# GRU recurrence: the low half of r times h from one scan over triples, with the r gate held in SBUF

## The chip, the core and the metric

The kernel runs on one core of a Trainium2 chip. The core has a matrix engine (TensorE, rows PE for matmuls and PEld for weight loads), a vector engine (VectorE, DVE), an activation engine (ScalarE, ACT), a general engine (GpSimd, POOL) and a queue engine for transfers (SyncE, SP). Each works through its own list of instructions in order; one engine waits for another, or for an earlier instruction of its own, on a semaphore. The metric is the device time of one execution in microseconds, the lower the better.

## The reference, cut to what matters

The whole program is a chain of four layers (a GRU and three other conditioning blocks, each followed by a feed-forward or mixture block). The change lies in the first block, a GRU over 512 time steps of 8 sequences with 256 features:

```python
def step(h, inp):
    x_t, prop = inp
    comb = jnp.concatenate([x_t, h], axis=-1)
    z = jax.nn.sigmoid(comb @ Wz + bz)
    r = jax.nn.sigmoid(comb @ Wr + br)
    comb2 = jnp.concatenate([x_t, r * h], axis=-1)
    h_cand = jnp.tanh(comb2 @ Wh + bh)
    h_new = (1.0 - z) * h + z * h_cand
    h_next = jnp.where(prop, jnp.tanh(h_new @ Wp + bp), h_new)   # prop: every 4th step
    return (h_next, h_new)
...
x = x + _L0_ffn_ref(_L0_cond_ref(x, cond_1024, ...), ...)
```

Every step needs the one before it, so the 512 steps are one serial chain. In each, r times h must be known before the product with Wh can begin.

## The kernel before

**Layout.** The state h lies transposed: 128 partitions, and 16 columns (2 halves of the 256 features times 8 sequences). Numbers are f32, but the matmuls of the recurrence take f16. So each f32 operand is cut into two f16 parts, high and low (the low part is what the rounding of the high part lost). Weights are cut likewise into two parts.

**Loops.** `TURNS` = 32 turns of `STEPS` = 16 steps. Inside a turn the input's share of the gates already lies in PSUM; a step adds the share of h. Every fourth step (`CHUNK`) ends with the propagation `tanh(h_new @ Wp + bp)`, and the next step starts from its result, the entry.

**A step, engine by engine.** TensorE adds h to the r gate with `recur` (line 2012): eight small matmuls with the high part of h (two weight parts, two row halves, two column halves), then four with its low part. ScalarE takes r = tanh of that (line 888; the sigmoid is 0.5 + 0.5 tanh of half, and the halves are folded into weights). VectorE forms (1 + r) times h twice: line 1370 writes it rounded to f16 (`rhpart[:, 0]`, the high half), line 1371 writes it in f32 (`rfull`), and line 1373, after a wait for 1371, subtracts the one from the other and writes the low half (`rhpart[:, 1]`). TensorE meanwhile does the z gate, and then the candidate gate (line 2109 calls `recur`): eight matmuls with the high half of r times h once it is there, and four with the low half once that is there. VectorE prepares the mix (lines 1376 and 1378), ScalarE takes the tanh of the candidate (line 894), and VectorE's scans make the new h: line 1385 in f16, line 1386 in f32 into `hist`, a part of the buffer that the trace calls GB. Line 1388 makes the low part of h, and line 1390 its negative half (`h_half`) for the next step's mix. After a propagation `split_entry` (lines 1252 to 1256) does the same for the entry.

**What else VectorE does in the recurrence.** Two sorts of work are put behind a step's end by fixed tables, in VectorE's one queue: pieces of weights that are cut into high and low (line 1263, eight steps of a turn, steps 0 to 3, 9 to 11 and 13, in 24 turns), and the routing of finished blocks of tokens (lines 1279 to 1332, in the trace mostly as `r_all`), three instructions behind steps 4 to 7, 14 and 15, one behind steps 8 and 12, and the rest of a block behind step 0 of the turn after. Those of the routing depend on one another. Whatever is still in the queue stands ahead of line 1370 of the next step.

The order is held by waits on counted semaphores; the one that opens VectorE's part of a step is line 1366:

```python
dve.wait_ge(r_ready, n + 1)
```

Of the kernel before, what the change touches and what calls it, by code (L numbers as in the profile page):

```python
# [17 lines left out]
F16 = mybir.dt.float16  # L18
U32 = mybir.dt.uint32
ALU = mybir.AluOpType  # L20
ACT = mybir.ActivationFunctionType
AX_X = mybir.AxisListType.X

P = 128
B, T, D = 8, 512, 256
KD = D // P
# [6 lines left out]
HSCALE = 256.0  # L33
WSCALE = 256.0
GSCALE = HSCALE * WSCALE
# [30 lines left out]
def build_program(nc, t, out):  # L66
    ctx = ExitStack()
    with ctx:
        def sb(name, shape, dt=F32):
            return ctx.enter_context(nc.sbuf_tensor(name, shape, dt))  # L70
# [17 lines left out]
        banks = [ctx.enter_context(nc.psum_tensor(f"bank{i}", [P, 512], F32)) for i in range(8)]  # L88
# [174 lines left out]
        hist = GB[:, 8192 - STEPS * 2 * KD * B:8192].rearrange("p (s j) -> p s j", s=STEPS)  # L263
        odd = lambda x: x.rearrange("p (j two) -> p j two", two=2)[:, :, 1]
# [2 lines left out]
        entry_s = sb("entry_s", [P, KD * B])  # L267
        h_high = sb("h_high", [P, 2 * KD * B], F16)
        h_low = sb("h_low", [P, KD * B], F16)
        rhpart = sb("rhpart", [P, 2, KD * B], F16)  # L270
        rfull = sb("rfull", [P, KD * B])
        h_half = sb("h_half", [P, KD * B])
        mix_times = sb("mix_times", [P, 2 * KD * B])
        gate_r, gate_z, entry_psum = ([banks[i * 4 + g][:, 384:384 + KD * B] for i in range(2)] for g in (0, 1, 3))
        mix_plus = [banks[7 - i * 4][:, 448:448 + 2 * KD * B] for i in range(2)]


# [9 lines left out]
        r_ready, z_ready, c_ready, p_ready = (sem(f"{n}_ready") for n in "rzcp")  # L287
        rh_part, rest_ready = sem("rh_part"), sem("rest_ready")
        h_part, h_full = sem("h_part"), sem("h_full")
        e_part, e_full = sem("e_part"), sem("e_full")  # L290
        half_ready, mix_ready = sem("half_ready"), sem("mix_ready")
# [133 lines left out]
        wscale = lambda g: WSCALE / (2 if g == 2 else 1)  # L425
        X_QUARTER = 2 * 16
        G_LOADED = [j // 2 * 48 + (48 if j % 2 else 80) for j in range(NTILE)]
        V2_STORED, RH_REST = 16, T

        ysrc = yg[YFIRST:].rearrange("(c j s p) d -> p j c s d", c=2, j=NTILE, s=NSUB)  # L430
        made_logits = lambda j: NBLK + NTILE + (j + 1 if j < 2 else 2 * j - 1)
# [401 lines left out]
        def _(act):  # L833
# [13 lines left out]
            def gate_in(b, s):  # L847
                return b[:, 0:2 * STEPS * B].rearrange("p (m c) -> p m c", m=KD)[:, :, s * B:(s + 1) * B]

            def flat(x):  # L850
                return x[:].rearrange("p (k b) -> p k b", k=KD)
# [32 lines left out]
            def gru_turn(it, r_bank, z_bank, c_bank, p_bank):  # L884
                for s in range(STEPS):
                    n = it * STEPS + s + 1
                    act.wait_ge(r_psum, n)
                    nc.scalar.activation(flat(gate_r[it % 2]), gate_in(r_bank, s), ACT.Tanh, scale=0.5 / GSCALE).then_inc(r_ready, 1)  # L888
                    act.wait_ge(z_psum, n)
                    nc.scalar.activation(flat(gate_z[it % 2]), gate_in(z_bank, s), ACT.Tanh, scale=0.5 / GSCALE).then_inc(z_ready, 1)  # L890
                    act.wait_ge(c_psum, n)
# [28 lines left out]
            link = Link(act, ac)  # L920
# [207 lines left out]
            for g in range(3):  # L1128
                for m in range(KD):
                    first = nc.scalar.activation(gb0[:, g, m:m + 1], banks[6][:, g * KD + m:g * KD + m + 1], ACT.Identity,  # L1130
                                                 scale=0.5 if g < 2 else 1.0, bias=gb2[:, g, m:m + 1])
# [90 lines left out]
        def _(dve):  # L1222
            link = Link(dve, vc)
# [25 lines left out]
            def split_entry(n, src):  # L1249

                dve.wait_ge(p_ready, n)
                nc.vector.tensor_scalar(odd(h_high[:]), src, HSCALE, None, ALU.mult).then_inc(e_part, 1)
                dve.wait_ge(e_part, 2 * n - 1)
                nc.vector.scalar_tensor_tensor(h_low[:], src, HSCALE, odd(h_high[:]), ALU.mult, ALU.subtract).then_inc(e_part, 1)
                nc.vector.tensor_scalar(entry_s[:], src, HSCALE, None, ALU.mult).then_inc(e_full, 1)
                nc.vector.tensor_scalar(h_half[:], src, -0.5 * HSCALE, None, ALU.mult).then_inc(half_ready, 1)

# [86 lines left out]
            ROUTE_AT = {4: 3, 5: 3, 6: 3, 7: 3, 8: 1, 12: 1, 14: 3, 15: 3}  # L1344

            NP = STEPS // CHUNK
            split_entry(1, entry[:])
            dve.wait_ge(rw_loaded, 9 * 16)
            dve.wait_ge(prefer_ready, 2 * E + 7)
# [9 lines left out]
            for it in range(TURNS):  # L1359
                if it:  # L1360
                    routes.append(route_turn(it))
                for s in range(STEPS):
# [4 lines left out]
                    if s % CHUNK == 0:  # L1367

                        dve.wait_ge(e_full, n // CHUNK + 1)
                    nc.vector.scalar_tensor_tensor(rhpart[:, 0], gate_r[it % 2], 1.0, h, ALU.add, ALU.mult).then_inc(rh_part, 1)  # L1370
                    nc.vector.scalar_tensor_tensor(rfull[:], gate_r[it % 2], 1.0, h, ALU.add, ALU.mult).then_inc(rest_ready, 1)
                    dve.wait_ge(rest_ready, n + 1)
                    nc.vector.tensor_tensor(rhpart[:, 1], rfull[:], rhpart[:, 0], ALU.subtract).then_inc(rh_part, 1)

                    dve.wait_ge(z_ready, n + 1)
                    nc.vector.tensor_scalar(odd(mix_times[:]), gate_z[it % 2], 0.5 * HSCALE, 0.5 * HSCALE, ALU.mult, ALU.add)
                    dve.wait_ge(half_ready, n + 1)
                    nc.vector.scalar_tensor_tensor(odd(mix_plus[it % 2]), gate_z[it % 2], 1.0, h_half[:], ALU.subtract, ALU.mult
                                                   ).then_inc(mix_ready, 1)

# [6 lines left out]
                    dve.wait_ge(h_full, n + 1)  # L1387
                    nc.vector.tensor_tensor(h_low[:], odd(hist[:, s]), odd(h_high[:]), ALU.subtract).then_inc(h_part, 1)
                    if (s + 1) % CHUNK:
                        nc.vector.tensor_scalar(h_half[:], odd(hist[:, s]), -0.5, None, ALU.mult).then_inc(half_ready, 1)  # L1390
                    piece = pieces_of(it, s)
                    if piece is not None:
# [575 lines left out]
        def _(pe):  # L1968
# [121 lines left out]
            def gru_turn(it, gates, next_gates):  # L2090

                bias, inputs = projections((it + 1) & (TURNS - 1), *next_gates)
                own_bias, _ = projections(it, *gates)
                h_parts, rh_parts = (odd(h_high[:]), h_low[:]), (rhpart[:, 0], rhpart[:, 1])
                def entered(a, s):
                    pe.wait_ge(e_part, (it * NP + s // CHUNK) * 2 + a + 1)
                    if it and s == 0 and a == 0:
# [608 lines left out]
```

## Time and profile before

| | us |
|---|---|
| median of 3 runs | 2691.25 |
| lowest, highest | 2690.36, 2691.27 |
| the profiled execution | 2693.06 |
| its span, first to last instruction | 2691.3 |
| recurrence, about 28 to 1245 of the span | 1217 |

| engine | busy, us | share of the span |
|---|---|---|
| PE | 2454.4 | 91% |
| DVE | 1691.7 | 63% |
| ACT | 1124.9 | 42% |
| POOL | 428.0 | 16% |

The busy shares are averages over stages that differ. The recurrence is a serial chain, and the matmuls there are tiny (8 columns), so the 91% of PE says little about it: what counts is who waits for whom within one step. Times in the timeline are from the span's start. An instruction of VectorE can start while the one before it is still finishing, so the rows of one engine overlap.

### The profile page before, as it was taken

How to read it: one execution, taken by the hardware profiler on the slowest of the kernel's cores; microseconds unless marked ns; L12 is line 12 of the kernel's file. 1: busy time of each engine (PE TensorE's matmuls, PEld its weight loads, DVE VectorE, ACT ScalarE, POOL GpSimd, SP SyncE). 2: the span in 40 equal slices, each digit the busy share in tenths (PEclk: the TensorE clock that was granted, in tenths of full speed). 3: DMA queues.
4: the chain of work that ended last, by engine and by line, in shares of the span. 5: the costliest groups of instructions: out<-in, count | busy, mean ns of one | idle time of the engine just before them, and what ended most of it. 6: DMA issues, size and time to landing. Idle time of an engine off the chain costs nothing.

```text
span 2691.3 us, 79647 instructions
## 1 busy us (share of the span) xinstructions
PE 2454.4 (91%) x29990; PEld 1917.9 (71%) x29991; DVE 1691.7 (63%) x8081; ACT 1124.9 (42%) x3464; POOL 428.0 (16%) x487
## 2 busy tenths in 40 slices
PE   6999999999999999997999999799997998899987
PEld 5777777777777777776999999555575433388476
DVE  4666666666666666665555555566664598852565
ACT  2223333333333333223666666211353666543654
POOL 1001000000000000000111111133353000000444
PEclk9999999999999999999999999899997899999989
DMA  9925545211221211303777777421355442100124
GB/s 310 351 93 179 183 167 206 73 58 62 65 73 59 68 58 66 117 7 122 265 248 254 256 254 247 152 95 64 97 155 160 145 133 87 43 0 0 34 82 139
DMA packets 180680, 351.54 MB, mean 131 GB/s; under 512 B 34760, under 2 KB 108312, under 8 KB 168600
## 3 DMA queue, kind: packets, MB, share of 16 engines
q1 hardware_dynamic: 157944, 293.64, 33.0%
q0 software_dynamic: 20512, 51.93, 5.8%
q8 instruction: 200, 3.28, 0.5%
q10 hardware_dynamic: 1920, 1.84, 0.2%
q14 instruction: 104, 0.85, 0.1%
HBM read 194.97 MB, written 152.38 MB: 129 GB/s over the span
## 4 chain that ended last, share of the span: by engine, by line
PE 73%; DVE 15%; ACT 6%; issue 4%; DMA 2%; POOL 0%; SPq 0%; POOLq 0%; DVEq 0%; ACTq 0%
PE bank L2012 19%; PE bank L2187 8%; PE bank L2198 8%; PE bank L1999 7%; PE bank L2297 4%; DVE rhpart L1370 3%; PE bank L2569 3%; ACT bank L888 2%; PE bank L2351 2%; PE bank L2306 2%; PE bank L2365 2%; PE bank L2659 2%; DVE h_high L1385 2%; PE bank L2463 2%; PE bank L2446 2%
## 5 line engine op out<-in xcount | busy, mean ns | idle before, releaser
L2012 PE MATMUL bank<-h_high,WB 128*128 128x8 f16 x9216 | 417.5, 169 | 31.0 <-DVE h_high L1385 23.7
L2012 PEld LDWEIGHTS bank<-h_high,WB 128*128 128x128 f16 x9216 | 340.9, 105 | 115.8 <-DVE h_high L1385 94.0
L2012 PE MATMUL bank<-rhpart,WB 128*128 128x8 f16 x6144 | 285.6, 171 | 77.3 <-DVE rhpart L1370 10.4
L2012 PEld LDWEIGHTS bank<-rhpart,WB 128*128 128x128 f16 x6144 | 242.2, 106 | 120.7 <-DVE rhpart L1370 120.5
L2012 PE MATMUL bank<-h_low,WB 128*128 128x8 f16 x4608 | 297.0, 170 | 0.0
L1999 PE MATMUL bank<-XT,WB 128*128 128x128 f32 x768 | 295.4, 482 | 0.0
L2187 PE MATMUL bank<-WA,WB 128*128 128x256 f16 x1872 | 257.4, 274 | 2.6 <-DMA b_up<-b_cols 2.6
L2198 PE MATMUL bank<-WB,hid 128*128 128x256 f16 x1872 | 255.3, 273 | 0.0
L888 ACT ACTIVATE bank<-bank 128x16 f32<-128x16 f32 x512 | 86.0, 168 | 402.2 <-PE bank L2012 402.2
L1488 DVE SCALAR_TENSOR_TENSOR hid<-WA,hid 128x256 f16<-128x256 f32 x312 | 132.1, 424 | 188.3 <-ACT hid L941 188.3
L1385 DVE TENSOR_TENSOR_SCAN h_high<-mix_times,bank 128x32 f16<-128x32 f32 x512 | 113.0, 221 | 199.4 <-ACT bank L894 199.4
L784 POOL DMA_INDIRECT expert_rows<-WA,y_dest x156 | 153.3, 983 | 439.6 <-DVE WA L1512 354.3
L2012 PEld LDWEIGHTS bank<-h_low,WB 128*128 128x128 f16 x4608 | 213.0, 106 | 11.8
L2187 PEld LDWEIGHTS bank<-WA,WB 128*128 128x128 f16 x1872 | 184.3, 98 | 25.3 <-DMA b_up<-b_cols 3.0
L894 ACT ACTIVATE bank<-bank 128x16 f32<-128x16 f32 x512 | 86.0, 168 | 277.8 <-PE bank L2012 277.8
L937 ACT ACTIVATE WA<-bank,b_up 128x256 f32<-128x256 f32 x312 | 147.9, 474 | 127.6 <-PE bank L2187 127.5
L2198 PEld LDWEIGHTS bank<-WB,hid 128*128 128x128 f16 x1872 | 183.5, 98 | 21.1
L1999 PEld LDWEIGHTS bank<-XT,WB 128*128 128x128 f32 x768 | 192.7, 312 | 0.7
L760 POOL TENSOR_TENSOR hid<-GB,unscale 128x128 f32<-128x128 f32 x64 | 29.4, 460 | 1029.3 <-DVE GB L1386 677.5
L941 ACT ACTIVATE hid<-WA 128x256 f16<-128x256 f32 x312 | 130.2, 417 | 9.9
L890 ACT ACTIVATE bank<-bank 128x16 f32<-128x16 f32 x512 | 86.0, 168 | 77.8 <-PE bank L2012 77.7
L2297 PE MATMUL bank<-XT,WB 128*128 128x512 f32 x256 | 118.4, 606 | 0.0
(389 smaller groups left out, 4462.8 us busy)
## 6 DMA issues: line engine op xcount, KB each, us to landing
WB<-w_parts SPq DMA_DIRECT2D x80, 1024.0 KB, 5.3
tile_rows<-WA SPq DMA_DIRECT2D x32, 2176.0 KB, 12.5
WA<-tile_rows SPq DMA_DIRECT2D x78, 272.0 KB
WB<-in_L_ffn_w SPq DMA_DIRECT2D x36, 512.0 KB, 5.0
w_parts<-WB SPq DMA_DIRECT2D x36, 512.0 KB, 3.3
GB<-gates SPq DMA_DIRECT2D x7, 2048.0 KB
WA<-expert_rows SPq DMA_DIRECT2D x16, 512.0 KB, 5.3
WA<-in_L_ffn_b SPq DMA_DIRECT2D x40, 128.0 KB, 5.5
```

The source lines that it names most:

```text
L784: nc.gpsimd.indirect_dma_start(yg, bass.IndirectOffsetOnAxis(ap=y_dest[:, x, s:s + 1], axis=0), yrow[:, x % 2, s], None).then_inc(yrow_sto ...
L888: nc.scalar.activation(flat(gate_r[it % 2]), gate_in(r_bank, s), ACT.Tanh, scale=0.5 / GSCALE).then_inc(r_ready, 1)
L890: nc.scalar.activation(flat(gate_z[it % 2]), gate_in(z_bank, s), ACT.Tanh, scale=0.5 / GSCALE).then_inc(z_ready, 1)
L937: nc.scalar.activation(hid_full[:, f % RING], banks[f % RING][:, 0:ET], ACT.Gelu, bias=b0_up[:, i, f:f + 1], scale=1.0 / GSCALE).then_inc( ...
L941: nc.scalar.mul(hid_pair[:, f, 0], hid_full[:, f % RING], HSCALE).then_inc(hid_high, 1)
L1385: nc.vector.tensor_tensor_scan(h_high[:], mix_times[:], mix_plus[it % 2], 0.0, ALU.mult, ALU.add).then_inc(h_part, 1)
L1488: V.scalar_tensor_tensor(hid_pair[:, f, 1], hid_full[:, f % RING], HSCALE, hid_pair[:, f, 0], ALU.mult, ALU.subtract).then_inc(ffn[0]["hid ...
L1999: nc.tensor.matmul(gate_banks[g][:, m * W:(m + 1) * W], wx[:, g, k, m * P:(m + 1) * P], xview[:, k, bass.ds(it * STEPS, STEPS)], start=Fal ...
L2012: last = nc.tensor.matmul(bank[:, m * width + s * B:m * width + (s + 1) * B], wpart[:, g, w, k, m * P:(m + 1) * P], part[a][:, k * B:(k + ...
L2187: last = nc.tensor.matmul(banks[f % RING][:, 0:ET], w0_up[i][:, w, k, f * P:(f + 1) * P], xgT_pair[:, i, x, k], start=k + w + x == 0, stop ...
L2198: last = nc.tensor.matmul(banks[4 + i][:, m * D:(m + 1) * D], hid_pair[:, h, x, half_of(m)], w0_down[i][:, w, h], start=h + w + x + m == 0 ...
L2297: last = nc.tensor.matmul(banks[u % RING][:], (wsh1, wsh3)[u % 2][:, k, u // 2 * P:(u // 2 + 1) * P], XT[:, k, cols(j)], start=k == 0, sto ...
```

## The change

It gives VectorE another way to the low half of r times h. ScalarE writes r into every third element of a new SBUF buffer `rh_ops` (48 columns of f32: triples of zero, r and h), instead of into PSUM. h is copied into the third element of each triple: by a new `tensor_copy` behind line 1388 in three of four steps, and by a new `tensor_scalar` in `split_entry` after a propagation. The high half is written by the same operation as before, now into every third element of `rh_high`, whose other elements hold -1. One scan over the 48 elements then yields the low half: with the state s, each element makes s times `rh_ops` minus `rh_high`, so a triple runs 0 times s plus 1, then r times 1 plus 1, then h times (1 + r) minus the high half. The f32 product and the subtraction are gone. The wait for `half_ready` stands ahead of the high half instead of ahead of the mix. TensorE reads the halves with a step of three elements. Two memsets run once. The semaphore `rest_ready` is no longer counted up in the recurrence, and its later user counts from 0 instead of from 512.

```diff
+        rh_high = sb("rh_high", [P, 3 * KD * B], F16)
+        rh_low = sb("rh_low", [P, 3 * KD * B], F16)
+        rh_ops = sb("rh_ops", [P, 3 * KD * B])
-        V2_STORED, RH_REST = 16, T
+        V2_STORED, RH_REST = 16, 0
...
-                    nc.scalar.activation(flat(gate_r[it % 2]), gate_in(r_bank, s), ACT.Tanh, scale=0.5 / GSCALE).then_inc(r_ready, 1)
+                    nc.scalar.activation(flat(second(rh_ops[:])), gate_in(r_bank, s), ACT.Tanh, scale=0.5 / GSCALE).then_inc(r_ready, 1)
...
+                nc.vector.tensor_scalar(third(rh_ops[:]), src, HSCALE, None, ALU.mult)
                 nc.vector.tensor_scalar(entry_s[:], src, HSCALE, None, ALU.mult).then_inc(e_full, 1)
...
+            nc.vector.memset(rh_ops[:], 0.0)
+            link(nc.vector.memset(rh_high[:], -1.0))
...
-                    nc.vector.scalar_tensor_tensor(rhpart[:, 0], gate_r[it % 2], 1.0, h, ALU.add, ALU.mult).then_inc(rh_part, 1)
-                    nc.vector.scalar_tensor_tensor(rfull[:], gate_r[it % 2], 1.0, h, ALU.add, ALU.mult).then_inc(rest_ready, 1)
-                    dve.wait_ge(rest_ready, n + 1)
-                    nc.vector.tensor_tensor(rhpart[:, 1], rfull[:], rhpart[:, 0], ALU.subtract).then_inc(rh_part, 1)
+                    dve.wait_ge(half_ready, n + 1)
+                    nc.vector.scalar_tensor_tensor(third(rh_high[:]), second(rh_ops[:]), 1.0, h, ALU.add, ALU.mult).then_inc(rh_part, 1)
+                    dve.wait_ge(rh_part, 2 * n + 1)
+                    nc.vector.tensor_tensor_scan(rh_low[:], rh_ops[:], rh_high[:], 0.0, ALU.mult, ALU.subtract).then_inc(rh_part, 1)
...
-                    dve.wait_ge(half_ready, n + 1)
...
                     if (s + 1) % CHUNK:
+                        nc.vector.tensor_copy(third(rh_ops[:]), odd(hist[:, s]))
                         nc.vector.tensor_scalar(h_half[:], odd(hist[:, s]), -0.5, None, ALU.mult).then_inc(half_ready, 1)
...
-                h_parts, rh_parts = (odd(h_high[:]), h_low[:]), (rhpart[:, 0], rhpart[:, 1])
+                h_parts, rh_parts = (odd(h_high[:]), h_low[:]), (third(rh_high[:]), third(rh_low[:]))
```

VectorE's list from the arrival of r to the mix, an ordinary step, before:

```order
L1370 SCALAR_TENSOR_TENSOR rhpart<-bank,GB 128x16 [waits r_ready]
L1371 SCALAR_TENSOR_TENSOR rfull<-bank,GB 128x16
L1373 TENSOR_TENSOR rhpart<-rfull,rhpart 128x16 [waits rest_ready]
L1376 TENSOR_SCALAR mix_times<-bank 128x16 [waits z_ready]
L1378 SCALAR_TENSOR_TENSOR bank<-bank,h_half 128x16 [waits half_ready]
```

The same stretch with the change (the line numbers have moved; GB is `hist`, bank is PSUM):

```order
L1377 SCALAR_TENSOR_TENSOR rh_high<-rh_ops,GB 128x16 [waits half_ready,r_ready]
L1379 SCALAR_TENSOR_TENSOR rh_low<-rh_ops,rh_high 128x48 [waits rh_part]
L1382 TENSOR_SCALAR mix_times<-bank 128x16 [waits z_ready]
L1383 SCALAR_TENSOR_TENSOR bank<-bank,h_half 128x16
```

Three instructions have become two, and the second (the scan, listed under the same name as a `scalar_tensor_tensor`) covers 48 columns and waits for the first.

VectorE's list from the end of step 5 of a turn to the r of step 6, before (`r_all` is the routing's scratch):

```order
L1388 TENSOR_TENSOR h_low<-GB,h_high 128x16 [waits h_full]
L1390 TENSOR_SCALAR h_half<-GB 128x16
L1293 TENSOR_REDUCE r_all<-r_all 128x1 [waits place_step]
L1296 TENSOR_SCALAR r_all<-r_all 128x8 [waits place_step]
L1300 SCALAR_TENSOR_TENSOR r_all<-r_all 128x8 [waits place_step]
L1370 SCALAR_TENSOR_TENSOR rhpart<-bank,GB 128x16 [waits r_ready]
```

The same place with the change:

```order
L1393 TENSOR_TENSOR h_low<-GB,h_high 128x16 [waits h_full]
L1395 COPY rh_ops<-GB 128x16
L1396 TENSOR_SCALAR h_half<-GB 128x16
L1297 TENSOR_REDUCE r_all<-r_all 128x1 [waits place_step]
L1300 TENSOR_SCALAR r_all<-r_all 128x8 [waits place_step]
L1304 SCALAR_TENSOR_TENSOR r_all<-r_all 128x8 [waits place_step]
L1377 SCALAR_TENSOR_TENSOR rh_high<-rh_ops,GB 128x16 [waits half_ready,r_ready]
```

One instruction more stands ahead of the routing work, and so ahead of the next step's high half.

## Rows read from the trace of the kernel before

**Rows 1.** The page, chain that ended last: share of the span by engine.
```profile
PE 73%; DVE 15%; ACT 6%; issue 4%; DMA 2%; POOL 0%; SPq 0%; POOLq 0%; DVEq 0%; ACTq 0%
```
**Rows 2.** Windows, the recurrence: length; busy (count) by engine; TensorE's granted clock; DMA.
```profile
28.00:1245.00 1217.00, 1108.48 (x21324) 951.55 (x21322) 811.54 (x5891) 367.52 (x1942) 93.20 (x124) 1.00 0.34 117
```
**Rows 3.** Timeline, step 6 of turn 20: start us, length us, engine, line, operation, names.
```profile
802.57 0.17 DVE L1390 TENSOR_SCALAR h_half<-GB 128x16 f32<-128x16 f32 x1
802.65 0.15 DVE L1293 TENSOR_REDUCE r_all<-r_all 128x1 f32<-128x8 f32 x1
...
802.81 0.29 PEld L2012 LDWEIGHTS bank<-h_high,WB 128*128 128x128 f16 x8
...
803.02 0.17 ACT L888 ACTIVATE bank<-bank 128x16 f32<-128x16 f32 x1 [0.94 <-PE bank L2012]
803.03 0.18 PEld L2012 LDWEIGHTS bank<-h_low,WB 128*128 128x128 f16 x4
...
803.10 0.17 DVE L1300 SCALAR_TENSOR_TENSOR r_all<-r_all 128x8 f32<-128x8 f32 x1
803.22 0.17 DVE L1370 SCALAR_TENSOR_TENSOR rhpart<-bank,GB 128x16 f16<-128x16 f32 x1
...
803.44 0.47 PEld L2012 LDWEIGHTS bank<-rhpart,WB 128*128 128x128 f16 x12 [0.23 <-DVE rhpart L1370]
...
803.51 0.18 DVE L1373 TENSOR_TENSOR rhpart<-rfull,rhpart 128x16 f16<-128x16 f32 x1
```
**Rows 4.** VectorE's groups in the recurrence: shapes, xcount | busy us, mean ns | idle.
```profile
L1385 DVE TENSOR_TENSOR_SCAN h_high<-mix_times,bank 128x32 f16<-128x32 f32 x512 | 113.0, 221 | 199.4 <-ACT bank L894 199.4
L1386 DVE TENSOR_TENSOR_SCAN GB<-mix_times,bank 128x32 f32<-128x32 f32 x512 | 100.0, 195 | 0.0
...
L1373 DVE TENSOR_TENSOR rhpart<-rfull,rhpart 128x16 f16<-128x16 f32 x512 | 89.8, 175 | 17.5 <-DVE rfull L1371 0.2
...
L1263 DVE SCALAR_TENSOR_TENSOR WB<-WB 128x256 f16<-128x256 f32 x192 | 80.4, 419 | 0.0
L1370 DVE SCALAR_TENSOR_TENSOR rhpart<-bank,GB 128x16 f16<-128x16 f32 x384 | 67.0, 174 | 70.6 <-ACT bank L888 65.0
```
**Rows 5.** ScalarE's groups, the whole span (bank is PSUM, other names are SBUF).
```profile
L888 ACT ACTIVATE bank<-bank 128x16 f32<-128x16 f32 x512 | 86.0, 168 | 402.2 <-PE bank L2012 402.2
...
L862 ACT COPY GB<-bank 128x512 f32<-128x512 f32 x32 | 19.0, 592 | 1.8 <-PE bank L2031 1.6 <-issue 0.2
...
L872 ACT COPY XT<-bank 128x256 f32<-128x256 f32 x24 | 9.1, 379 | 0.0
...
L866 ACT ACTIVATE r_all<-r_all 128x1 f32<-128x1 f32 x32 | 6.1, 191 | 2.0 <-DVE r_all L1306 2.0
...
L1038 ACT COPY gT<-bank 32x128 f32<-32x128 f32 x8 | 1.9, 241 | 6.5 <-PE bank L2432 6.5
```
**Rows 6.** VectorE's groups after the recurrence: scans, and operands in PSUM and SBUF.
```profile
L1840 DVE TENSOR_TENSOR_SCAN WB<-WB,WA 64x512 f32<-64x512 f32 x8 | 9.7, 1216 | 0.3
...
L1418 DVE SCALAR_TENSOR_TENSOR q_all<-q_all 128x32 f32<-128x32 f32 x8 | 1.5, 192 | 0.3
L1604 DVE TENSOR_TENSOR q_all<-bank,rcb 128x32 f32<-128x32 f32 x8 | 1.5, 192 | 26.0 <-PE bank L2264 26.0
...
L1426 DVE TENSOR_TENSOR_SCAN GB<-ones,GB 1x8 f32<-1x8 f32 x2 | 0.3, 162 | 0.1
```
**Rows 7.** Timeline, step 1 of turn 20, VectorE's queue at the arrival of r.
```profile
791.38 0.17 ACT L888 ACTIVATE bank<-bank 128x16 f32<-128x16 f32 x1 [0.62 <-PE bank L2012]
...
791.53 0.15 DVE L1332 CAST slots<-r_all 128x1 uint32<-128x1 f32 x1
791.61 0.17 DVE L1370 SCALAR_TENSOR_TENSOR rhpart<-bank,GB 128x16 f16<-128x16 f32 x1
```
**Rows 8.** Timeline, step 0 of turn 20, whose high half has two waits.
```profile
789.25 0.17 ACT L888 ACTIVATE bank<-bank 128x16 f32<-128x16 f32 x1 [0.79 <-PE bank L2012]
...
789.45 0.17 DVE L1370 SCALAR_TENSOR_TENSOR rhpart<-bank,entry_s 128x16 f16<-128x16 f32 x1
```

More of the change, by code:

```diff
@@ L269, in build_program @@
         h_low = sb("h_low", [P, KD * B], F16)
-        rhpart = sb("rhpart", [P, 2, KD * B], F16)
-        rfull = sb("rfull", [P, KD * B])
+        third = lambda x: x.rearrange("p (j three) -> p j three", three=3)[:, :, 2]
+        second = lambda x: x.rearrange("p (j three) -> p j three", three=3)[:, :, 1]
+        rh_high = sb("rh_high", [P, 3 * KD * B], F16)
+        rh_low = sb("rh_low", [P, 3 * KD * B], F16)
         h_half = sb("h_half", [P, KD * B])
         mix_times = sb("mix_times", [P, 2 * KD * B])
-        gate_r, gate_z, entry_psum = ([banks[i * 4 + g][:, 384:384 + KD * B] for i in range(2)] for g in (0, 1, 3))
+        gate_z, entry_psum = ([banks[i * 4 + g][:, 384:384 + KD * B] for i in range(2)] for g in (1, 3))
+        rh_ops = sb("rh_ops", [P, 3 * KD * B])
         mix_plus = [banks[7 - i * 4][:, 448:448 + 2 * KD * B] for i in range(2)]
```

## The prediction

> **What bounds the kernel now.** I read the chain of waits first. Its shares, PE 73%, DVE 15%, ACT 6% [rows 1], say that the end hangs on a relay between engines, not on one of them alone. The windows view then gives the place that the change touches: the recurrence lasts 1217 us, at a granted TensorE clock of 1.00, so at the higher of its two levels (2.4 GHz), and with DMA at a share of 0.34 [rows 2]. In 512 steps that is 2.38 us each, propagations included, and the steps are serial. So one nanosecond on the path of every step is worth 0.51 us, and no other resource is near its end.
>
> Third comes the timeline of one step [rows 3]. ScalarE's tanh for r starts at 803.02 and lasts 168 ns [rows 5], so it ends at 803.19. VectorE starts the high half at 803.22, 0.03 later, and takes 174 ns [rows 4], to 803.39. TensorE's first load of the candidate gate follows at 803.44, 0.05 later. The reader is to look at the length of those twelve loads now. In the z gate, whose operands are all there, eight loads start at 802.81 and the next four 0.22 later, and these last 0.18: 0.40 for twelve. The candidate's twelve take 0.47. Four of them last 0.18, so the ninth starts at 803.44 + 0.47 - 0.18 = 803.73. The low half (line 1373, start 803.51, 175 ns [rows 4]) ends at 803.685, 0.05 before. That is the distance which TensorE keeps to the high half too. So the low half is on the path in each step, and TensorE stands 0.07 us for it; loads overlap, so the idle column of the twelve shows the wait for line 1370 alone. A low half that came earlier would gain, up to 0.07 us a step (36 us in all), and after that the high half would bind.
>
> **The low half.** Before, counted from the start of line 1370: line 1373 starts 0.29 later (803.51 - 803.22) and takes 175 ns, end at 465 ns. With the change: the high half takes 174 ns; the scan waits for it, and the idle time before line 1373, 17.5 us in 512 [rows 4], prices such a wait of VectorE for itself at 34 ns; then the scan. Three scans stand in the trace: 512 columns 1216 ns [rows 6], 32 columns 221 ns [rows 4], 8 columns on one partition 162 ns [rows 6]. The first two give (1216 - 221) / 480 = 2.07 ns per column, and so 221 + 16 x 2.07 = 254 ns for 48; from the third it is 162 + 40 x 2.07 = 245. I take 250. The low half then ends at 174 + 34 + 250 = 458 ns: 7 ns earlier. The ends: 228 ns (the second scan of line 1386, 195 ns [rows 4], which overlaps the one before, plus 33) is 29 ns earlier; 259 ns (the whole of 1216 / 512 = 2.375 per column for the 16 more) is 2 ns later. Two short instructions go and one long one comes; the path hardly notices.
>
> **ScalarE's r.** Before, from PSUM to PSUM, 16 columns take 168 ns. No row shows 16 columns from PSUM to SBUF. The copies of line 862 (512 columns, 592 ns) and line 872 (256 columns, 379 ns) do go there, at 0.83 ns per column; for 16 columns that is 379 - 240 x 0.83 = 179 ns: 11 ns more [rows 5]. The ends: line 866, one column from SBUF to SBUF, 191 ns, so 23 ns more; line 1038, only 32 partitions, 241 - 112 x 0.83 = 148 ns, so 20 ns less. I take 11, since the two copies are the rows on 128 partitions with this source and target. It is on the path in each step.
>
> **The high half.** It now reads r from SBUF. With operands in SBUF alone 32 columns take 192 ns (line 1418), with one from PSUM also 192 ns (line 1604) [rows 6], so I cost it at nothing. The Trainium skill puts it otherwise. Its page "VectorE: DVE Perf Modes", section "The TRN2 errata — SBUF-src ops pay a fixed extra latency per instruction", gives VectorE 58 cycles of fixed cost from SBUF and 120 from PSUM at 0.96 GHz; by this I estimate 65 ns less for each high half, some 33 us over 512 steps, where the pair of rows gives 0. The trace does not agree with it, and the rows decide.
>
> **The waits.** The added wait for `half_ready` ahead of the high half I cost at nothing: in step 0 that instruction has two waits already and starts at 789.45, 0.03 after r's end (789.25 + 0.168) [rows 8], as with one. `h_half` itself ends at 802.74, 0.45 before r [rows 3]. If that cover were gone, the routing work behind it and the high half would both stand, at 5 us for each 10 ns. The mix stays behind the low half in the queue, and ScalarE wants it only at the candidate's tanh, behind all twelve matmuls. On TensorE the twelve matmuls are the same, with operands in steps of three; I cost that at nothing too. `rest_ready` only counts from another start.
>
> **The copy of h.** This is the part that weighs. It is one more instruction in VectorE's queue behind line 1388 (or in `split_entry`), and it pushes what follows by 0.08 us (802.57 to 802.65, the distance of two such neighbours [rows 3]). In most steps VectorE then idles until r comes, and the push is hidden by that. Not where routing work is queued. In step 6 its last instruction starts at 803.10 and takes 0.17, and one that waits for nothing can start some 0.08 before its predecessor's end, as the same neighbours show. The high half could start at about 803.185 and starts at 803.22: 0.035 to spare. Of the push 0.08 - 0.035 = 0.045 is left, and r comes 0.011 later, so 0.035 shows. I find this pattern four times in a turn, at steps 0, 5, 6 and 7, in 31 turns: 124 x 0.035 = 4.3 us. Step 1 has nothing to spare: r ends at 791.55, and the high half starts at 791.61 right behind the routing [rows 7]. There 0.08 - 0.011 = 0.07 shows, where a weight piece was queued too: 192 pieces [rows 4] at 8 a turn are 24 turns, 1.7 us. Step 8 has more room, and I leave it out. The memsets run once, ahead of the first step: 0.2 us.
>
> **The sum.** Per step 11 - 7 = 4 ns, times 512: 2.0 us. With 4.3, 1.7 and 0.2 it is 8.2 us. The profiled execution takes 2693.06 us (its span 2691.3 and 1.8 around it) and would take 2701.3; it stands 1.8 above the median, so against the median of 2691.25 I predict 2699.5 us. What comes behind the recurrence begins later by the same amount and is otherwise as before.
>
> **The rivals.**
> - *It comes out even.* ScalarE needs no longer for SBUF, and the scan is at 245 ns. Then each step gains 12 ns, 6.1 us, and the push shows more: 124 x 0.045 + 24 x 0.08 = 7.5 us. With the memsets that is +1.6 us, 2692.9. For it: the 16 columns are so few that the target may not show. Against: both copies of line 862 and 872 point to more than 168 ns. Chance 0.24.
> - *Faster: the scan's start overlaps.* The place is the ninth load of the candidate gate, where TensorE stands 0.07 us. If the scan costs 228 ns and r no more than now, each step gains 29 ns, 14.8 us, less 7.5 and 0.2: 2684.1. With my price for r the sum turns to a gain from a scan below 250 - 16 = 234 ns. For it: line 1386. Against: that scan waits for nothing, this one waits for the high half. Chance 0.07.
> - *Faster: a cheaper read of r.* The high half gets shorter because nothing of it comes from PSUM. Nearest in the rows is line 1390, all SBUF, 0.17 against 0.174 [rows 3, 4]: 4 ns, 2 us less than my forecast, 2697.4. Against: the equal 192 ns of rows 6. The errata section of the page named above is the rule for it, and by its figures the time would be 2666. I give the case that this rule holds a chance of 0.03.
> - *Slower than that.* ScalarE's write is like line 866, 23 ns more (r's target has a step of three), and the scan 259 ns: 25 ns a step, 12.8 us; of the push 124 x 0.022 + 24 x 0.057 = 4.1 us is left; with 0.2 it is +17.1, 2708.4. For it: steps of three in ScalarE's target have no row. Against: the write of so few columns. Chance 0.18.
>
> **How the numbers follow.** My forecast has 0.48. Its own range, with r at 5 to 16 ns more and the scan at 245 to 254, is 2694.5 to 2703.5. A change of this kernel can be told from none at about 0.2%, 5.4 us, so slower begins at 2696.6: 0.42 of the forecast's 0.48 and the last rival's 0.18, 0.60 together. Within 0.2% lie the even case and the rest of the forecast, 0.30. Faster have 0.10, the two cases above. For the range I take in ScalarE's lower end (20 ns less: 13.8 us less with the scan's 7, and 10.7 more for the push, 2688) and most of the faster case, and some room over the last rival for operands in steps of three: 2686 to 2712.
>
> **What would show it.** The new profile shows the scan's group near 250 ns, ScalarE's r near 179, the high half at 174, and the low half ending about 0.46 after the high half's start. The twelve loads then still take some 0.46 to 0.47 in place of 0.40. In steps 0, 1, 5, 6 and 7 the high half starts later than 0.03 behind r, by the amounts above. I would be wrong if ScalarE's row stayed at 168, if the scan were under 234, if the copy were hidden at steps 5 to 7, or if the eight loads of the high half became slower for their step of three.

## Result and the profile after

The changed kernel takes 2716.97 us (median of 4 runs, 2716.03 to 2717.66) against 2691.26 for the kernel before: 25.7 us more, a ratio of 1.0096 with a 95% interval of 1.0078 to 1.0113. The forecast was slower, at 2699.5, with a range up to 2712. So the direction was right, the size was a third of what came, and the time lies 5 us outside the range.

Where the time went shows in the first and the last high half of the recurrence. The view of one line gives its groups with the shortest, median and longest duration in ns, and the start of the first and the last one. First the kernel before, whose line 1370 makes the high half:

```profile
L1370 DVE SCALAR_TENSOR_TENSOR rhpart<-bank,GB x384: 161/175/176, 31.2 to 1242.5; 128x16 f16<-128x16 f32 x192
L1370 DVE SCALAR_TENSOR_TENSOR rhpart<-bank,entry_s x128: 174/175/176, 29.1 to 1236.1; 128x16 f16<-128x16 f32 x128
```

and the changed one, where it is line 1377:

```profile
L1377 DVE SCALAR_TENSOR_TENSOR rh_high<-rh_ops,GB x384: 178/186/189, 31.3 to 1267.2; 128x16 f16<-128x16 f32 x192
L1377 DVE SCALAR_TENSOR_TENSOR rh_high<-rh_ops,entry_s x128: 185/186/188, 29.1 to 1260.7; 128x16 f16<-128x16 f32 x128
```

From 29.1 to the last it was 1213.4 us and is 1238.1: 24.7 us more inside the recurrence, so nearly all of the loss. I call this figure the length of the recurrence below. It comes from one profiled execution of each kernel. Turns of one execution differ by about 0.1 us, so I estimate it to be good to some half a microsecond; the median of the kernel before lay between 2690.93 and 2692.08 in the sets of runs below. The granted clock in the stretch is 1.00 as before [rows 2] (windows view, columns as there):

```profile
28.00:1266.00 1238.00, 1108.37 (x21274) 950.00 (x21272) 841.37 (x5872) 378.26 (x1938) 88.32 (x123) 1.00 0.34 115
```

The groups of the recurrence in the changed kernel, with the mean duration in ns behind the busy time, answer to [rows 4, 5]:

```profile
L1379 DVE TENSOR_TENSOR_SCAN rh_low<-rh_ops,rh_high 128x48 f16<-128x48 f32 x512 | 131.8, 258 | 17.9
L891 ACT ACTIVATE rh_ops<-bank 128x16 f32<-128x16 f32 x512 | 97.8, 191 | 402.0 <-PE bank L2018 402.0
...
L1377 DVE SCALAR_TENSOR_TENSOR rh_high<-rh_ops,GB 128x16 f16<-128x16 f32 x384 | 71.4, 186 | 55.3 <-ACT rh_ops L891 42.0
L1395 DVE COPY rh_ops<-GB 128x16 f32<-128x16 f32 x384 | 66.1, 172 | 0.0
```

r takes 191 ns instead of 168, the high half 186 instead of 174, the scan 258. The timeline of step 6 of turn 20 answers to [rows 3]:

```profile
818.57 0.17 DVE L1396 TENSOR_SCALAR h_half<-GB 128x16 f32<-128x16 f32 x1
...
818.73 0.29 PEld L2018 LDWEIGHTS bank<-h_high,WB 128*128 128x128 f16 x8
...
818.93 0.19 ACT L891 ACTIVATE rh_ops<-bank 128x16 f32<-128x16 f32 x1 [0.94 <-PE bank L2018]
818.95 0.18 PEld L2018 LDWEIGHTS bank<-h_low,WB 128*128 128x128 f16 x4
819.10 0.17 DVE L1304 SCALAR_TENSOR_TENSOR r_all<-r_all 128x8 f32<-128x8 f32 x1
819.19 0.18 DVE L1377 SCALAR_TENSOR_TENSOR rh_high<-rh_ops,GB 128x16 f16<-128x16 f32 x1
...
819.40 0.26 DVE L1379 TENSOR_TENSOR_SCAN rh_low<-rh_ops,rh_high 128x48 f16<-128x48 f32 x1
819.42 0.29 PEld L2018 LDWEIGHTS bank<-rh_high,WB 128*128 128x128 f16 x8 [0.29 <-DVE rh_high L1377]
...
819.71 0.19 PEld L2018 LDWEIGHTS bank<-rh_low,WB 128*128 128x128 f16 x4
```

Three things are to be seen. The low half is still what TensorE stands for: in the z gate the four low loads follow the eight high ones after 0.22 (818.73 to 818.95), in the candidate gate after 0.29 (819.42 to 819.71), and these start 0.05 after the scan's end (819.40 + 0.258). Second, the scan starts 0.21 after the high half and not 0.29 like the subtraction, and yet the low half gains nothing: it ends 0.47 after the high half's start in this step, as before, and 0.478 after it by the mean of all steps, where it was 0.465. Third, the high half starts 0.07 after r's end (818.93 + 0.191 = 819.12) instead of 0.03: the copy has pushed the routing into it. At step 1, which answers to [rows 7], it is worse, 0.12 behind r's end at 807.21, where it was 0.06:

```profile
807.02 0.19 ACT L891 ACTIVATE rh_ops<-bank 128x16 f32<-128x16 f32 x1 [0.62 <-PE bank L2018]
...
807.25 0.15 DVE L1336 CAST slots<-r_all 128x1 uint32<-128x1 f32 x1
807.33 0.19 DVE L1377 SCALAR_TENSOR_TENSOR rh_high<-rh_ops,GB 128x16 f16<-128x16 f32 x1
```

The sum by these rows: r 23 ns and the high half 12 ns; behind it 34 + 258 = 292 ns to the end of the low half, where it was 465 - 174 = 291. That is 36 ns a step, 18.4 us in 512 steps. The other 6.3 us are left for the push in the queue and for TensorE. Why r and the high half got longer the rows don't tell: each has changed in two ways at once, the memory and the step between columns. That was the question for the chip.

### The profile page after: what moved, and what is told of

It is laid out like the page before. It is cut to its first block, busy times and chain, and to the rows that moved or that the text cites. A ratio compares the mean times of both kernels' runs of the same rounds, so it can differ in the third digit from the quotient of the medians.

```text
span 2714.2 us, 80035 instructions
## 1 busy us (share of the span) xinstructions
PE 2455.0 (90%) x29990; PEld 1916.8 (71%) x29991; DVE 1723.7 (64%) x8084; ACT 1135.1 (42%) x3464; POOL 422.2 (16%) x487
## 4 chain that ended last, share of the span: by engine, by line
PE 73%; DVE 13%; ACT 6%; issue 4%; DMA 2%; SPq 1%; POOL 0%; POOLq 0%; DVEq 0%; ACTq 0%
PE bank L2018 20%; PE bank L2204 7%; PE bank L2193 7%; PE bank L2005 7%; PE bank L2303 4%; DVE rh_high L1377 4%; ACT rh_ops L891 3%; PE bank L2575 3%; PE bank L2357 2%; PE bank L2312 2%; PE bank L2371 2%; PE bank L2665 2%; PE bank L2469 2%; PE bank L2452 1%; PE bank L2678 1%
## 5 line engine op out<-in xcount | busy, mean ns | idle before, releaser
L2018 PE MATMUL bank<-rh_high,WB 128*128 128x8 f16 x4096 | 192.4, 171 | 99.6 <-DVE rh_high L1377 99.6
L891 ACT ACTIVATE rh_ops<-bank 128x16 f32<-128x16 f32 x512 | 97.8, 191 | 402.0 <-PE bank L2018 402.0
L2018 PEld LDWEIGHTS bank<-rh_high,WB 128*128 128x128 f16 x4096 | 148.8, 105 | 143.0 <-DVE rh_high L1377 143.0
L897 ACT ACTIVATE bank<-bank 128x16 f32<-128x16 f32 x512 | 86.0, 168 | 302.7 <-PE bank L2018 302.7
L1379 DVE TENSOR_TENSOR_SCAN rh_low<-rh_ops,rh_high 128x48 f16<-128x48 f32 x512 | 131.8, 258 | 17.9
L2018 PE MATMUL bank<-rh_low,WB 128*128 128x8 f16 x2048 | 138.3, 174 | 0.0
```

The lines of the kernel that those rows point to most:

```text
L891: nc.scalar.activation(flat(second(rh_ops[:])), gate_in(r_bank, s), ACT.Tanh, scale=0.5 / GSCALE).then_inc(r_ready, 1)
L1379: nc.vector.tensor_tensor_scan(rh_low[:], rh_ops[:], rh_high[:], 0.0, ALU.mult, ALU.subtract).then_inc(rh_part, 1)
L2018: last = nc.tensor.matmul(bank[:, m * width + s * B:m * width + (s + 1) * B], wpart[:, g, w, k, m * P:(m + 1) * P], part[a][:, k * B:(k + ...
```

## Experiments

All comparisons are with the kernel before, run on the same chip.

| run | median, us | over before | ratio, 95% interval | recurrence, us | over before |
|---|---|---|---|---|---|
| changed kernel | 2716.97 | 25.7 | 1.0096 (1.0078 to 1.0113) | 1238.1 | 24.7 |
| r in SBUF, plain | 2702.47 | 11.5 | 1.0044 (1.0027 to 1.0061) | 1223.0 | 9.6 |
| r in SBUF, step of three | 2707.35 | 16.4 | 1.0063 (1.0046 to 1.0080) | 1226.8 | 13.4 |
| halves with a step of three | 2698.53 | 7.6 | 1.0031 (1.0019 to 1.0044) | 1219.6 | 6.2 |
| halves with a step of two | 2693.20 | 1.8 | 1.0006 (0.9996 to 1.0015) | 1215.0 | 1.6 |
| copy of h alone | 2697.18 | 6.3 | 1.0025 (1.0013 to 1.0036) | 1218.9 | 5.5 |
| changed, no copy | 2711.80 | 19.7 | 1.0077 (1.0060 to 1.0094) | 1233.3 | 19.9 |
| changed, scan undone | 2718.10 | 26.0 | 1.0105 (1.0086 to 1.0123) | 1239.7 | 26.3 |
| changed, triples in PSUM | 2731.01 | 38.9 | 1.0147 (1.0130 to 1.0164) | 1252.6 | 39.2 |
| the same, waits exchanged | 2708.39 | 17.0 | 1.0057 (1.0040 to 1.0073) | 1228.5 | 15.1 |
| triples in PSUM, no copy | 2731.25 | 39.2 | 1.0151 (1.0134 to 1.0168) | 1250.6 | 37.2 |
| the same, waits exchanged | 2698.67 | 7.2 | 1.0025 (1.0015 to 1.0036) | 1220.8 | 7.4 |

### r in SBUF, columns side by side

```diff
-        gate_r, gate_z, entry_psum = ([banks[i * 4 + g][:, 384:384 + KD * B] for i in range(2)] for g in (0, 1, 3))
+        gate_z, entry_psum = ([banks[i * 4 + g][:, 384:384 + KD * B] for i in range(2)] for g in (1, 3))
+        gate_r = [sb(f"gate_r{i}", [P, KD * B])[:] for i in range(2)]
```

> The kernel before with one edit: ScalarE's r gate goes to a plain SBUF buffer of 16 columns side by side, and the high half and the f32 product read it there. Theory T1 (the place): ScalarE's write to SBUF costs its 23 ns more (191 instead of 168) whatever the step between columns, and the high half's 12 ns more (186 instead of 174) come from reading r in SBUF; then each step is about 35 ns longer, 18 us in all, 2709. Theory T2 (the step of three): the place costs nothing or the 11 ns that the copies suggest; r stays at 168 to 179 and the high half at 174; 0 to 6 us, 2691 to 2697.

Its groups in the recurrence (r, the high half, the f32 product):

```profile
L889 ACT ACTIVATE gate_r<-bank 128x16 f32<-128x16 f32 x512 | 93.7, 183 | 402.4 <-PE bank L2013 402.4
...
L1371 DVE SCALAR_TENSOR_TENSOR rhpart<-gate_r,GB 128x16 f16<-128x16 f32 x384 | 67.1, 175 | 74.6 <-ACT gate_r L889 71.8
L1372 DVE SCALAR_TENSOR_TENSOR rfull<-gate_r,GB 128x16 f32<-128x16 f32 x384 | 64.6, 168 | 0.0
```

Neither theory is right alone. The place costs ScalarE 15 ns (183 for 168), neither 23 nor 0 to 11. The high half, which now reads r from SBUF, takes 175 as before: reading is not what made it longer, and it is not cheaper either. The f32 product takes 168 where it took about 165. The loss, 9.6 us or 19 ns a step, is the 15 of r and 4 at the low half, which by the mean of the steps ends 469 ns after the high half's start instead of 465.

### r in SBUF, every third column

```diff
...
+        gate_r = [second(sb(f"gate_r{i}", [P, 3 * KD * B])[:]) for i in range(2)]
```

> As the run before, but r is written to and read from every third column of a 48 column SBUF buffer. T1 (the place): no different from the run with plain columns, r 191, high half 186, about +18 us. T2 (the step): here the 191 appears, 12 us more than with plain columns, and if reading with a step also costs, the high half's 186 too, 18 us more.

```profile
L890 ACT ACTIVATE gate_r<-bank 128x16 f32<-128x16 f32 x512 | 98.5, 192 | 401.3 <-PE bank L2014 400.4 <-issue 0.9
...
L1372 DVE SCALAR_TENSOR_TENSOR rhpart<-gate_r,GB 128x16 f16<-128x16 f32 x384 | 67.3, 175 | 76.5 <-ACT gate_r L890 76.2
```

The step costs r another 9 ns, so the 23 of the changed kernel are both: 15 for the place and 8 or 9 for the step. Reading r with a step leaves the high half at 175. T1 had put the high half's 12 ns down to reading r in SBUF, and T2 had left room for reading with a step; neither shows.

### The halves in every third f16 column

```diff
-        rhpart = sb("rhpart", [P, 2, KD * B], F16)
...
+        rh_high = sb("rh_high", [P, 3 * KD * B], F16)
+        rh_low = sb("rh_low", [P, 3 * KD * B], F16)
+        rhpart = [third(rh_high[:]), third(rh_low[:])]
```

> The kernel before with one edit: the two halves of r times h lie in every third f16 column (written so by VectorE, read so by TensorE); r stays in PSUM, product and subtraction stay. T1 (the place): high half 174, low half 175 as before, at most the 4 ns that the four low loads and the candidate's end lost (2 us), 2691 to 2693. T2 (the step): the high half's 186 appears here, and the low half is longer too; 12 to 24 ns a step and the 4 of TensorE, 8 to 14 us, 2699 to 2705.

The low half (line 1376) and the high half (line 1373):

```profile
L1376 DVE TENSOR_TENSOR rh_low<-rfull,rh_high 128x16 f16<-128x16 f32 x512 | 95.4, 186 | 17.5
...
L1373 DVE SCALAR_TENSOR_TENSOR rh_high<-bank,GB 128x16 f16<-128x16 f32 x384 | 70.8, 184 | 70.4 <-ACT bank L891 61.6
```

Of the high half's 12 ns 10 are the writing of f16 with a step of three: 184 for 174 with nothing else changed at that instruction, and 186 for 175 at the subtraction. The other 2 no run separates. The f32 product starts early whatever the high half's length, so only one of the two counts here: by the means of the steps the low half ends 476 ns after the high half's start instead of 465, and from there to the candidate's tanh it is 405 ns instead of 402. In all it is 6.2 us, 12 ns a step, under T2's 8 to 14 us.

### The halves in every second f16 column

The same edit with a step of two, to see whether the price grows.

> The kernel before with the two halves of r times h in every second f16 column instead of every third (the other edit of this kind had the third). Theory H (the price grows with the step): high half near 179, low half near 180, 5 ns each, about half the loss, 2 to 5 us. Rival I (any step costs the same): high 185 and low 186 again, 13 ns a step, 6 to 7 us. Rival J (two is free, three is not): no change.

```profile
L1376 DVE TENSOR_TENSOR rh_low<-rfull,rh_high 128x16 f16<-128x16 f32 x512 | 92.1, 180 | 17.5
...
L1373 DVE SCALAR_TENSOR_TENSOR rh_high<-bank,GB 128x16 f16<-128x16 f32 x384 | 68.2, 178 | 70.5 <-ACT bank L891 59.3
```

It grows: 174, 178, 184 for steps of one, two and three, 175, 180, 186 at the low half. By these rows theory H holds and I and J fall; the time, 1.6 us in the recurrence, lies just under H's 2 to 5 us and is too little for the medians to tell from nothing.

### The copy of h alone

```diff
+                nc.vector.tensor_scalar(third(rh_ops[:]), src, HSCALE, None, ALU.mult)
                 nc.vector.tensor_scalar(entry_s[:], src, HSCALE, None, ALU.mult).then_inc(e_full, 1)
...
+                        nc.vector.tensor_copy(third(rh_ops[:]), odd(hist[:, s]))
                         nc.vector.tensor_scalar(h_half[:], odd(hist[:, s]), -0.5, None, ALU.mult).then_inc(half_ready, 1)
```

> The kernel before with one addition: h is copied into every third column of a buffer that nobody reads, at the two places of the change (behind the low part of h, and in the entry's split). By the prediction's push (0.08 us, not relieved by a later r): 0.045 us at steps 0, 5, 6 and 7 of 31 turns and 0.08 at step 1 of 24 turns, 7.5 us, 2699, with r and both halves as long as before. Rival: the copy is hidden or the queue behind it closes up, 0 to 2 us, and the lost time of steps 0 and 1 in the changed kernel comes from the added waits.

The timeline of step 1 of turn 20, where the high half starts 0.13 after r's end at 795.06; it was 0.06 [rows 7]:

```profile
794.89 0.17 ACT L890 ACTIVATE bank<-bank 128x16 f32<-128x16 f32 x1 [0.62 <-PE bank L2016]
...
795.12 0.15 DVE L1335 CAST slots<-r_all 128x1 uint32<-128x1 f32 x1
795.19 0.17 DVE L1373 SCALAR_TENSOR_TENSOR rhpart<-bank,GB 128x16 f16<-128x16 f32 x1
```

The push is there: 5.5 us in the recurrence, 6.3 in the median, for the 7.5 of the prediction's terms and 0 to 2 of the rival. An instruction that nobody reads, on an engine that is busy 63% of the time, costs 0.2%.

### The changed kernel without the copy

The mix needs the negative half of h anyway. Written into the third column of the triples it serves the scan too, if the constant is 2 instead of -1.

```diff
-                nc.vector.tensor_scalar(third(rh_ops[:]), src, HSCALE, None, ALU.mult)
-                nc.vector.tensor_scalar(h_half[:], src, -0.5 * HSCALE, None, ALU.mult).then_inc(half_ready, 1)
+                nc.vector.tensor_scalar(third(rh_ops[:]), src, -0.5 * HSCALE, None, ALU.mult).then_inc(half_ready, 1)
...
-            link(nc.vector.memset(rh_high[:], -1.0))
+            link(nc.vector.memset(rh_high[:], 2.0))
...
-                        nc.vector.tensor_copy(third(rh_ops[:]), odd(hist[:, s]))
-                        nc.vector.tensor_scalar(h_half[:], odd(hist[:, s]), -0.5, None, ALU.mult).then_inc(half_ready, 1)
+                        nc.vector.tensor_scalar(third(rh_ops[:]), odd(hist[:, s]), -0.5, None, ALU.mult).then_inc(half_ready, 1)
...
```

> The changed kernel without the copy of h: the negative half of h, which the mix needs anyway, is written into the third column of the triples in its place, and the constant in the other columns is 2 instead of -1, so that the scan makes the same low half (0 minus 2, then r times -2 minus 2, then -h/2 times that minus the high half). VectorE has one instruction less a step, and less than the kernel before. Theory A: the push is gone, steps 0, 1, 5, 6 and 7 are as long as the others of their kind, 40 ns a step are left, 20.5 us: 2711.5. Rival C (those steps are late through the added waits): they stay late, 2716.

The high half and the negative half of h:

```profile
L1375 DVE SCALAR_TENSOR_TENSOR rh_high<-rh_ops,GB 128x16 f16<-128x16 f32 x384 | 71.7, 187 | 76.4 <-ACT rh_ops L890 76.0
L1393 DVE TENSOR_SCALAR rh_ops<-GB 128x16 f32<-128x16 f32 x384 | 66.0, 172 | 0.0
```

2711.80, as theory A has it. The idle time ahead of the high half is the wait for r again, 76.0 of 76.4 us, where it was 42.0 of 55.3 in the changed kernel; by the means of the turns after the first the high half starts 33 to 43 ns behind r's end at steps 0, 1, 5, 6 and 7, and 48 to 100 in the changed kernel. The recurrence ends 4.8 us earlier than in the changed kernel, so the copy's share of the 24.7 is 4.8; the added waits, which stay here, are not what made those steps late. The remaining 19.9 us are 39 ns a step.

### The changed kernel with the scan undone

```diff
...
-                    dve.wait_ge(rh_part, 2 * n + 1)
-                    nc.vector.tensor_tensor_scan(rh_low[:], rh_ops[:], rh_high[:], 0.0, ALU.mult, ALU.subtract).then_inc(rh_part, 1)
+                    nc.vector.scalar_tensor_tensor(rfull[:], second(rh_ops[:]), 1.0, h, ALU.add, ALU.mult).then_inc(rest_ready, 1)
+                    dve.wait_ge(rest_ready, n + 1)
+                    nc.vector.tensor_tensor(third(rh_low[:]), rfull[:], third(rh_high[:]), ALU.subtract).then_inc(rh_part, 1)
```

> The changed kernel with the scan undone alone: the low half comes from the f32 product and the subtraction again, which read r from the triples and write every third column; the copy of h stays, unread. Theory A (the scan as such is a small gain that its layout hides): high half 186, low half ending some 490 ns after the high half's start instead of 479, so 4 to 6 us slower than the changed kernel, 2721 to 2723. Rival E (the scan is what lost the 13 ns at the low half): 2710 to 2713.

The low half (the subtraction) and the high half:

```profile
L1381 DVE TENSOR_TENSOR rh_low<-rfull,rh_high 128x16 f16<-128x16 f32 x512 | 95.6, 187 | 17.7 <-DVE rfull L1379 0.3
...
L1378 DVE SCALAR_TENSOR_TENSOR rh_high<-rh_ops,GB 128x16 f16<-128x16 f32 x384 | 71.2, 185 | 55.9 <-ACT rh_ops L892 42.1
```

Between the two, and near neither: the recurrence is 1.6 us longer than in the changed kernel. The medians, each over the kernel before on its own chip, can't tell the two apart (26.0 and 25.7 us). By one profile of each, then, the scan is worth 3 ns a step over product and subtraction once its layout is in place. Rival E falls (nothing got faster); theory A had the sign and some three times the size.

### The triples in PSUM

r's place and step cost 23 ns together. The triples can lie in PSUM instead, as r did, in two buffers that take turns. In this run ScalarE also waits for `half_ready`, so for VectorE's write of h into the same bank.

```diff
-        rh_ops = sb("rh_ops", [P, 3 * KD * B])
+        rh_ops = [banks[7 - i * 4][:, 400:400 + 3 * KD * B] for i in range(2)]
...
+                    act.wait_ge(half_ready, n)
                     act.wait_ge(r_psum, n)
...
```

> The changed kernel with the triples of zero, r and h in PSUM instead of SBUF (and a wait on half_ready ahead of ScalarE's r, so that no two engines meet in the bank). Theory A (the loss is a sum of parts: r into SBUF 15 ns, its step of three 8 ns, the f16 halves' step of three 11 ns, the copy's push some 5.5 us once for all): r falls back to 168 with or without the step, the high half stays at 186, the scan at about 258; 17 ns a step are left, 8.7 us, and the push, about 6 us: 2706. Rival B (the step of three costs ScalarE wherever it writes): r at 176, 4 us more, 2710.

The second run takes this edit and the one without the copy together:

> Both edits together: triples in PSUM, negative half of h in their third column (the z gate is moved to SBUF, since the mix can't read two operands from PSUM; the mix has time for it). Theory A: 17 ns a step are left, 8.7 us over the kernel before, 2700, faster than the changed kernel and still not faster than before. Rival D (with the place and the push gone the scan pays): at or under the kernel before, 2691 or less.

Both missed by 25 to 31 us. r itself is back at 168 ns with its step of three, so rival B falls, but it starts late. Timeline of the first of the two, the z gate's first loads and r:

```profile
806.45 0.29 PEld L2022 LDWEIGHTS bank<-h_high,WB 128*128 128x128 f16 x8
...
806.71 0.17 ACT L892 ACTIVATE bank<-bank 128x16 f32<-128x16 f32 x1 [0.99 <-PE bank L2022]
```

0.26 lie between them, where the kernel before has 0.21 (802.81 to 803.02) [rows 3]; by the mean of the steps it is 264 ns in both runs, and 203 before. The view of the line of the wait for r_psum, the second of the two in the code, shows why: it has become an instruction of ScalarE's sequencer, 17 ns long, in each step (ACTq is the sequencer's queue):

```profile
L891 ACTq EVENT_SEMAPHORE  x512: 17/17/17, 28.9 to 1281.4; - x171
```

So r_psum, which comes last, was waited for apart, and that leaves half_ready, long over, as the wait of the tanh itself. Why 60 ns are lost by an instruction 17 long the trace doesn't show. The next two runs exchange the waits:

```diff
-                    act.wait_ge(half_ready, n)
                     act.wait_ge(r_psum, n)
+                    act.wait_ge(half_ready, n)
```

> The run with the triples in PSUM, with ScalarE's two waits ahead of r in the other order, so that the instruction itself waits for r_psum, which comes last, and half_ready is a wait of its own ahead of it. Theory F (a wait of its own that is met last costs ScalarE the 60 ns that r came late there): r starts as early as in the kernel before; left are 11 ns at the low half, 2 or 3 on TensorE and the copy's push, 7 and 5.5 us: 2704. Rival G (r was late because PSUM's bank is shared or because half_ready itself comes late): no faster than 2725.

> The same exchange of the two waits in the run with triples in PSUM and no copy of h. Theory F: only the 14 ns a step of the f16 halves' step of three and the scan are left, 7 us: 2698 to 2699, some 18 us faster than the changed kernel and not faster than the one before. Rival D (the scan pays once everything else is gone): 2691 or less. Rival G: no faster than 2725.

The same pair of rows, from another step, in the first of these two:

```profile
805.42 0.29 PEld L2022 LDWEIGHTS bank<-h_high,WB 128*128 128x128 f16 x8
...
805.62 0.17 ACT L892 ACTIVATE bank<-bank 128x16 f32<-128x16 f32 x1 [0.62 <-PE bank L2022]
```

0.20 again, and 204 and 203 ns by the means of the steps: r starts 60 ns sooner in both, for the order of two lines. Line 891 is now the wait for half_ready, and its first instruction starts at 23.2 instead of 28.9, ahead of the first r. The recurrence is 24.1 and 29.8 us shorter, 47 and 58 ns a step. With the copy it is less, since the late r had hidden a part of the push: the high half then started 37 ns behind r's end by the mean, and 50 now. Theory F holds, G falls. The second, with no copy, is the best form of the idea: 2698.67, 18 us under the changed kernel and 7 over the one before. Its groups, scan, r and high half:

```profile
L1380 DVE TENSOR_TENSOR_SCAN rh_low<-bank,rh_high 128x48 f16<-128x48 f32 x512 | 131.3, 256 | 18.1 <-DVE rh_high L1378 0.3
L892 ACT ACTIVATE bank<-bank 128x16 f32<-128x16 f32 x512 | 86.0, 168 | 403.1 <-PE bank L2020 403.1
...
L1378 DVE SCALAR_TENSOR_TENSOR rh_high<-bank,GB 128x16 f16<-128x16 f32 x384 | 71.0, 185 | 71.0 <-ACT bank L892 65.6
```

185 + 34 + 256 = 475 ns to the low half's end, where product and subtraction need 465: 10 of the 14 ns a step that are left; the other 4 lie behind the low half, up to the candidate's tanh (405 ns by the mean, 402 before). Rival D falls: even with no price for r and no copy the scan doesn't pay. The run with the copy came out at 15.1 us in the recurrence, not 12.5; so its push is near 7.7 us, more than the 5.5 of the copy alone. About half of the difference lies at step 0, where the high half starts 102 ns behind r's end, and 32 without the copy (80 with the copy alone, 43 before); why is open. No version here beats the kernel before.

## Why the prediction was wrong

**What held.** The low half binds in each step before and after; the scan and its wait take about as long as what they replace; the added wait for half_ready costs nothing that shows; reading r from SBUF is no cheaper; the copy's push is a term of some 5 us in the changed kernel, and it falls at the steps named: by the means of the turns after the first the high half starts 15 to 48 ns later behind r than before at steps 0, 1, 5, 6 and 7, and at no other step by more than 1. The prediction priced that push at 6.0 us; by the run without the copy it is 4.8. The later r hides more of it than I took: at steps 5 to 7 it is 15 to 21 ns instead of 35, and by the prediction's own sum 45 less r's 23 would have been 22.

**The first step that failed: r into SBUF.** I took 11 ns a step, from two copies with side by side columns, and 23 came: 6.1 us of the miss. A plain write to SBUF would have been 15. The step of three adds 8 or 9, and the prediction knew of the step ("steps of three in ScalarE's target have no row") but put it into a rival with a chance of 0.18 only.

**The second, as large: the high half.** "I cost it at nothing" looked at the operands that are read, and the run with r alone in SBUF confirms that part. The operand that is written had changed too, from side by side f16 to every third, and I gave that no price in the sum. All that stood for it was the "some room over the last rival for operands in steps of three" at the end of the range, 3.6 us. It cost 12 ns, 6.1 us, in the changed kernel; the halves alone show 10 at the high half. This is why the range ended below the result: the slower rival at 2708.4 holds r's 23 ns and a scan of 259, and adding 6.1 us for the high half makes 2714.5.

**The scan's term.** 250 ns were taken, from 245 and 254; it is 258, just under the upper end of 259: 4.1 us of the miss. With the high half's 12 the low half comes 13 or 14 ns later than before instead of 7 earlier.

**TensorE at nothing.** 39 ns a step remain without the copy, and r, high half and scan account for 36. The other 3 lie between the low half's end and the candidate's tanh (405 ns by the mean of the steps, 402 before): 1.5 us. The halves alone show the same 3, but 1 to 2 ns also come with operands side by side (403 with r in SBUF plain and with the copy alone), so that how much the steps of three cost TensorE stays open.

**The sum with the measured terms.** 23 for r, 12 for the high half, 1 for the rest of the low half and 3 for TensorE are 39 ns, 20.0 us; with 4.8 for the copy 24.8, and the recurrence shows 24.7. Against the prediction's 8.2 us that is 6.1 more at r, 6.1 at the high half, 4.1 at the scan and 1.5 behind it, less 1.2 at the copy: 16.6 of 16.5. The three parts tried alone, r with its step 13.4, the halves 6.2 and the copy 5.5, come to 25.1. That this is so near is in part luck: the run with r alone has 5 ns a step at the f32 product and the subtraction (470 ns for 465), which the changed kernel doesn't have, and the scan was not tried alone.

**The rivals.** That it comes out even, or faster by an overlapping scan, fell with r's 191 and the scan's 258. The cheaper read of r fell as well: with r in SBUF the high half takes 175, so the 58 and 120 cycles of the Trainium skill ("VectorE: DVE Perf Modes", the section on the TRN2 errata) don't show as a difference in this trace. The slower rival named r's target and its step of three, had r's 23 ns and nearly the scan's 258, and would have been the better forecast; it lacked the high half.

## What to carry to other kernels

When an operand is laid out anew to suit one instruction, price every instruction that writes or reads that layout, by its memory and by the step between its columns, the writers first. In a serial chain of short instructions each of them costs its fixed time, so a cleverer instruction that is as long as the two it replaces gains nothing, and a copy "off the path" is paid wherever the queue ahead of the path is full. Among several waits of one instruction, let the one that comes last be the instruction's own; on ScalarE, where it was tried here, that was the one written first in the code.

## What the runs showed of the hardware

- ScalarE, 16 f32 columns from PSUM: 168 ns into PSUM, with a step of three too; 183 into SBUF side by side; 192 into SBUF with a step of three. The Trainium skill says in "ScalarE: Activation LUTs", section "Step-by-step: what each stage is for", that PSUM is its faster target; the trace agrees, by 15 ns here.
- VectorE, 16 f16 columns written with a step of one, two, three: 174, 178, 184 ns; reading f32 with a step shows nothing (175 and 175). Of f32 a step of three costs less: the negative half of h takes 169 ns side by side and 172 in the triples.
- A scan over 48 columns, 258 ns from SBUF and 256 from PSUM, with 221 for 32: 2.2 to 2.3 ns a column.
- On ScalarE a wait of its own that is met last delays the instruction behind it by about 60 ns (264 ns for 203 and 204 from the z gate's first load to r, in two pairs of runs).
